# Layer norm of a graph layer: row sums as a second output of the add, squares on ScalarE

**Profile.** How to read it: one execution, slowest core, us unless ns; L and a number is a source line. 1 busy time by engine, 2 the same in 40 slices (tenths; PEclk the granted TensorE clock), 3 DMA queues, 4 the chain that set the end, 5 groups by cost and what they waited for, 6 DMA issues and landing times.

```text
span 518.0 us, 15120 instructions
## 1 busy us (share of the span) xinstructions
PE 431.0 (83%) x3338; PEld 404.2 (78%) x3338; DVE 315.4 (61%) x1015; ACT 99.6 (19%) x212; POOL 370.2 (71%) x399
## 2 busy tenths in 40 slices
PE   3789879878987988988887988988988988999873
PEld 1789869877877987877877878877978888889872
DVE  7466656765665555565665656565556656665486
ACT  6120220221121121121121111121111121120155
POOL 6777777777777777777777777777777777777212
PEclk9999999999999989999999989999889989999987
DMA  7534933333333333333333333333333333333006
GB/s 216 162 112 138 321 113 106 109 109 107 105 110 109 104 110 110 105 109 110 105 108 112 105 105 114 105 106 112 106 108 111 105 108 112 105 109 107 19 26 223
DMA packets 31875, 60.54 MB, mean 117 GB/s; under 512 B 8811, under 2 KB 19714, under 8 KB 31858
## 3 DMA queue, kind: packets, MB, share of 16 engines
q0 software_dynamic: 18240, 49.78, 33.2%
q1 hardware_dynamic: 12148, 9.81, 6.2%
q10 hardware_dynamic: 1470, 0.74, 0.5%
HBM read 57.11 MB, written 3.20 MB: 116 GB/s over the span
## 4 chain that ended last, share of the span: by engine, by line
PE 61%; DVE 10%; issue 9%; DVEq 8%; POOL 5%; DMA 2%; ACTq 2%; ACT 1%; SPq 0%; POOLq 0%
PE sums L843 33%; PE proj L807 27%; POOL rows L336 5%; DVEq L640 4%; DVE select L612 3%; DVE ring L618 2%; DVE ring L629 2%; ACTq L230 1%; DVE ring L631 1%; DVEq L629 1%; DMA single_rows<-in_x 1%; ACT z L518 1%; DMA rows<-in_x,staged 1%; DVE ln_stats L741 1%; DVEq L639 1%
## 5 line engine op out<-in xcount | busy, mean ns | idle before, releaser
L336 POOL DMA_INDIRECT rows<-in_x,staged x380 | 361.2, 950 | 117.2 <-issue 107.7
L843 PE MATMUL sums<-select,rows 128*128 128x128 f32 x1520 | 252.0, 292 | 65.2 <-DVE select L612 45.0
L843 PEld LDWEIGHTS sums<-select,rows 128*128 128x128 f32 x1520 | 208.0, 199 | 88.1 <-DVE select L612 45.8
L807 PE MATMUL proj<-ring,w_sb 128*128 (+1 forms) x1664 | 250.1, 281 | 0.0
L618 DVE TENSOR_TENSOR ring<-ring,sums 128x256 f32 x391 | 164.9, 422 | 135.6 <-PE sums L843 131.1
L807 PEld LDWEIGHTS proj<-ring,w_sb 128*128 128x128 f32 x1664 | 221.8, 198 | 0.1
L612 DVE TENSOR_SCALAR select<-lattice,key 128x128 f32<-128x128 f32 x391 | 125.2, 320 | 12.1 <-DVE ring L631 7.7
L412 ACT ACTIVATE staged<-source 128x4 int32 (+1 forms) x97 | 19.6, 203 | 251.5 <-PE sums L843 247.5
L467 ACT ACTIVATE ring<-zeros 128x2048 f32 (+1 forms) x23 | 43.9, 1910 | 0.0
L415 ACT ACTIVATE agg_t<-proj 128x128 f32 (+1 forms) x52 | 14.4, 277 | 148.0 <-issue 118.9
L629 DVE TENSOR_TENSOR ring<-ring (+1 forms) x24 | 10.2, 426 | 39.4 <-issue 39.4
(11 more groups left out here) (87 smaller groups left out, 75.1 us busy)
## 6 DMA issues: line engine op xcount, KB each, us to landing
single_rows<-in_x SPq DMA_DIRECT2D x880, 1.0 KB
single_rows<-in_x ACTq DMA_DIRECT2D x528, 1.0 KB
rows<-in_x,staged POOLq DMA_INDIRECT x380
z<-in_x SPq DMA_DIRECT2D x1, 3072.0 KB
w_sb<-in_L_gnn_weight SPq DMA_DIRECT2D x1, 2048.0 KB, 10.1
out<-z SPq DMA_DIRECT2D x3, 640.0 KB
out<-z SPq DMA_DIRECT2D x1, 512.0 KB
out<-z SPq DMA_DIRECT2D x1, 384.0 KB
```

The lines of the kernel that those rows point to most:

```text
L336: pool.indirect_dma_start(out=rows[0:edges, slot, :], out_offset=None, in_=x[:, :], in_offset=bass.IndirectOffsetOnAxis(ap=indices, axis=0 ...
L807: last = pe.matmul(proj[:, o, 0:P], w_sb[:, r, h, o * P:(o + 1) * P], ring[:, h, r, bass.ds(at, P)], start=(m == 0), stop=(m == STEPS // 2 ...
L843: last = pe.matmul(sums[:, k % SUM_SLOTS, half], rows[:, k, half] if period is None else single_rows[:, half], select[:, k % SEL_SLOTS, :, ...
```

**Starting point.**

- median of 3 runs: 520.06 us (519.42 to 520.18)
- the profiled execution's own time: 519.85 us
- its span in the profile: 518.0 us
- VectorE busy: 315.4 us (61%)
- ScalarE busy: 99.6 us (19%)
- GpSimd busy: 370.2 us (71%)
- statistics passes of the layer norm, VectorE, line 741: 25, from 495.02 to 512.7 us
- norms on ScalarE, line 518: 18
- norms on GpSimd, line 393: 5

**Reference program.**

```python
all_h = jnp.einsum('ni,rio->nro', h, weight)      # weight [8, 256, 256]
agg = jax.ops.segment_sum(all_h[src, rel], dst, num_segments=3125)
mean = jnp.mean(agg, axis=0)
var = jnp.mean(jnp.square(agg - mean), axis=0)
out = (agg - mean) * jax.lax.rsqrt(var + 1e-5) * gamma + beta
y = x + out
m = jnp.mean(y, axis=-1, keepdims=True)
v = jnp.var(y, axis=-1, keepdims=True)
return (y - m) / jnp.sqrt(v + 1e-5)
```

**Change tried.** For the tiles of sets 1 and 3 (5-9 and 15-18, nine tiles) VectorE adds x with an instruction that also gives the row's sum, and makes no statistics pass and no aggregation. ScalarE computes (sum - 256 z)^2 for these tiles, with the sum along the row as second output, and takes the root of it scaled by 1/256^3. These squares stand in ScalarE's program after the norms of the set before. The tiles that TensorE adds are now 1, 3, 10, 12, 14, 20, 21, 23 (eight instead of nine), and GpSimd norms ten tiles, 5-9 and 15-19, instead of five, so that ScalarE norms 13 instead of 18.

```diff
-PE_ADDS = (1, 3, 6, 8, 13, 14, 18, 20, 23)
-POOL_NORMS, DVE_NORMS = (12, 16, 17, 19, 21), (23, 24)
+SQUARE_SETS = (1, 3)
+PE_ADDS = (1, 3, 10, 12, 14, 20, 21, 23)
+POOL_NORMS, DVE_NORMS = (5, 6, 7, 8, 9, 15, 16, 17, 18, 19), (23, 24)
...
+        def measured(end):
+            return sum(t < end for t in range(TILES) if set_of(t) not in SQUARE_SETS)
...
             for g, (first, end) in enumerate(SETS):
-                act.wait_ge(ln_ready, end)
-                act.activation(ln_sd[:, first:end], ln[:, first:end, 1],
-                               ACT.Sqrt, bias=eps[:, 0:1]).then_inc(ln_sd_ready, 1)
+                if g in SQUARE_SETS:
+                    for t in range(first, end):
+                        act.wait_ge(z_ready, dve_adds.index(t) + 1 + ROW_SLOTS)
+                        act.activation(squares[:, t - first, :], z[:, t, :], ACT.Square, bias=ln[:, t, 0:1], scale=-float(DIM),
+                                       accum_out=ln_squares[:, t:t + 1]).then_inc(squared, 1)
+                    act.wait_ge(squared, end - measured(end))
+                    act.activation(ln_sd[:, first:end], ln_squares[:, first:end],
+                                   ACT.Sqrt, bias=eps[:, 0:1], scale=1.0 / DIM ** 3).then_inc(ln_sd_ready, 1)
+                else:
+                    act.wait_ge(ln_ready, measured(end))
+                    act.activation(ln_sd[:, first:end], ln[:, first:end, 1],
+                                   ACT.Sqrt, bias=eps[:, 0:1]).then_inc(ln_sd_ready, 1)
...
             def add_row(t):
                 dve.wait_ge(row_ready, t + 1)
-                if t not in PE_ADDS:
+                if set_of(t) in SQUARE_SETS:
+                    dve.scalar_tensor_tensor(z[:, t, :], z[:, t, :], 1.0, row_slot(t), ALU.mult, ALU.add,
+                                             accum_out=ln[:, t, 0:1]).then_inc(z_ready, 1)
+                elif t not in PE_ADDS:
                     dve.tensor_tensor(z[:, t, :], z[:, t, :], row_slot(t), ALU.add).then_inc(z_ready, 1)
 
             def row_stats(t):
+                if set_of(t) in SQUARE_SETS:
+                    return
...
             def aggregate(g):
-                dve.wait_ge(z_stats, SETS[g][1])
+                if g in SQUARE_SETS:
+                    return
+                dve.wait_ge(z_stats, measured(SETS[g][1]))
...
-                dve.scalar_tensor_tensor(ln_shift[:, part], ln[:, part, 0], -1.0, ln_rs[:, part],
+                dve.scalar_tensor_tensor(ln_shift[:, part], ln[:, part, 0], -1.0 / DIM if g in SQUARE_SETS else -1.0, ln_rs[:, part],
                                          ALU.mult, ALU.mult).then_inc(ln_shift_ready, 1)
```

More of the change, by code:

```diff
@@ L138, in build @@
         ln_sd = sb("ln_sd", [P, TILES])
+        squares = sb("squares", [P, GROUP, DIM])
+        ln_squares = sb("ln_squares", [P, TILES])
         ln_rs = sb("ln_rs", [P, TILES])
@@ L198, in build @@
         ln_shift_ready = sem("ln_shift_ready")
+        squared = sem("squared")
         normed, pool_normed, dve_normed = sem("normed"), sem("pool_normed"), sem("dve_normed")
```

**Effect.** New time over old: 1.0098, so slower.

The changed kernel took 524.52 us (median of 4 runs, 523.98 to 525.41) against 519.85 us for the kernel before on the same chip: a ratio of 1.0098, 95% interval 1.0079 to 1.0116. It is about 1% slower. Its profiled execution took 525.41 us, with a span of 523.5 us against 518.0.

The account below looks back on a forecast made before the run. Only the last 25 us were to change, bound by the in-order queues of VectorE and ScalarE. Last norms 4.7 us later plus 0.5 us for crowded stores gave 525.3 us, range 523.0 to 528.0.

Parts of the forecast that it names:

- The main cause: Reciprocal of set 1 on VectorE waits for ScalarE's root, behind five squares and set 0's five norms; VectorE idle some 3 us.
- The start times: VectorE's reciprocals of sets 1, 2 and 3 start at 506.0, 509.2 and 514.3 us, instead of 503.52, 506.81 and 509.62.
- The price of a square: On ScalarE, a square with a sum as second output costs about 0.5 us, estimated from the norm.
- The fear of 0.1 to 0.3 us more for each: High side: on ScalarE, reading out the sum may lengthen each square by that much, 1 to 2.5 us in all.
- the last stretch: From the reciprocal of set 3 to VectorE's last norms: 4.2 us, as before.
- the stores: At the end, GpSimd's nine row tiles come in two bursts, so the last stores crowd: 0.5 us more, an estimate.
- the fifth norm of set 2: On ScalarE between reciprocals of sets 2 and 3: one of five norms, together 2.4 us, ahead of four squares.
- what VectorE's saved work is worth: VectorE, last 25 us: nine passes and small aggregations go, one add comes; about 3.4 us saved by its work alone.
- The case for a faster kernel: Squares done before VectorE reaches the reciprocals, so the freed 3.4 us count whole: 516.7 us; chance of faster 0.05.

**Why the prediction was right, and where it was not.**

Predicted were 525.3 us, in a range of 523.0 to 528.0, with a chance of 0.92 for slower; measured were 524.52 us against 519.85, a ratio of 1.0098 (1.0079 to 1.0116).

**The main cause, as forecast.** The kernel became slower because ScalarE's nine squares were put on the path: a set's reciprocal on VectorE waits for the root, the root for the squares, and the squares stand in ScalarE's queue behind the norms of the set before. VectorE, in order, stood idle for 3.64 us ahead of the reciprocal of set 1 and for 3.68 us ahead of that of set 3. With the squares alone left out the kernel took 520.61 us, 3.9 us less, and the two gaps between reciprocals that the change had stretched, 6.05 and 5.27 us, fell to 3.44 and 3.17. With five of the norms moved from ScalarE to GpSimd and the squares kept, they fell to 4.57 and 4.29, just by the norms taken away: norms and squares add up on one chain. The squares waited for the norms ahead of them though their inputs were ready. The Trainium skill, in Perfetto Trace Analysis, section Tensor Engine Instruction (MATMUL, LD_WEIGHTS), calls the ACT, DVE and GpSimd execution queues strict FIFO. The trace agrees: the changed kernel's ScalarE began the first square at 503.22, right behind the fifth norm, though the last of the five sums had been read by VectorE at 501.23.

The squares are not the whole loss of 4.7 us. With the changed lists of tiles alone (which tiles TensorE adds and GpSimd norms) and all statistics passes kept, the kernel took 521.02 us, 1.2 us more than before. Squares 3.9, lists 1.2, less 0.4 for VectorE's lighter work, make up the 4.7.

**The start times.** The reciprocals of sets 1, 2 and 3 were forecast for 506.0, 509.2 and 514.3 us; they came at 506.21, 509.55 and 514.82. (The second was written 0.1 us low: 506.0 and the 3.3 us of before give 509.3.) The price of a square, taken from the norms as about 0.5 us, held: squares followed each other every 0.49 us, the 0.19 us read of the sum hidden half under the square itself and half under the next one. The fear of 0.1 to 0.3 us more for each did not come true.

**A step that failed: the last stretch.** From the reciprocal of set 3 to the last norms it was to take 4.2 us as before; it took 4.51. ScalarE now norms tile 21 as well as 20 ahead of the last root (1.02 us on the chain). The run with the new lists of tiles alone showed the same 4.51. Of what those lists cost, the sum held only the fifth norm of set 2.

**A step that failed: the stores.** The forecast added 0.5 us for stores that crowd at the end. From the last norms to the end it took 4.17 us before and 4.17 after, so this term is zero. It and the missing part of the stretch before it have opposite signs, which is partly why the total came so close: luck, not insight. The sum added 5.2 us; the spans of the two profiled executions differ by 5.5, the medians by 4.7.

**A step that failed: what VectorE's saved work is worth.** The case for a faster kernel, given little chance, said that the freed 3.4 us would count whole if the squares were done in time, for 516.7 us. With the squares left out altogether the kernel took 520.61 us, no faster than before. Already the five norms ahead of the root hold VectorE's reciprocal by 1.04 and 1.58 us. Between the runs with and without the nine statistics passes, both without squares and with the new lists, VectorE's busy time differed by 2.2 us and the median by 0.4. Before the change VectorE was busy for 8.79 of the 9 us from 499 to 508, and yet the chain that ended last already ran through ScalarE between the reciprocals of sets 1 and 3: five norms of set 1 (2.49 us) and four of set 2 (2.00 us). Between the reciprocals of sets 0 and 1 it had run through VectorE; without the squares, ScalarE's five norms (2.38 us) took that place at once.

**What is not settled.** How much of the loss is the order of ScalarE's work and how much its amount can't be split cleanly: with the squares ahead of the norms the kernel took 523.39 us, because the norms then came late for TensorE's adds, and these ran at a granted clock of 0.50 behind a stretch of little work, 4.2 us on the chain instead of 2.2. The profiled execution shows 5.4 us of loss behind the first reciprocal, the medians 4.7 in all; the executions without a trace may have differed in the stretch ahead, where the granted clock varies: from 493 to 496 us it was 0.83 in the profiled execution before and 0.58 in the one after, and from 496 to 499 us 0.60 and 0.85.

**What to carry to other kernels.**

Before work is moved from a busy engine to an idle one, follow who waits for the moved result, and what stands ahead of it in the queue of the idle engine: here 2.4 us of norms and 2.5 us of squares stood ahead of the root that a reciprocal waits for, on an engine that was 19% busy. A busy share near 100% in a stretch doesn't mean that relief there is time won: look at the chain that ended last, which here ran through the idle engine's norms before anything was changed. And a wait that is filled by issuing later work first only helps if that work is ready itself.

**What the runs showed of the hardware.**

A row sum as second output costs next to nothing beside the instruction that makes it. On VectorE the add of 128x256 with a sum shows as 0.41 us and a read of 0.08 us, in the timeline after:

```profile
498.36 0.41 DVE L754 SCALAR_TENSOR_TENSOR z<-z,sums 128x256 f32<-128x256 f32 x1
498.69 0.08 DVE L754 DVE_READ_ACCUMULATOR z<-z,sums 128x1 f32 x1
498.69 0.42 DVE L764 BATCH_NORM_STATS2 ln_stats<-z 128x6 f32<-128x256 f32 x1
```

The next instruction starts 0.33 us after the add, as behind a plain add; the read starts together with it. The Trainium skill, in Vector Engine (DVE) Microarchitecture Reference, section State that persists across instructions, names the accumulator and the separate instruction that reads it, and the rows show that instruction. On ScalarE the read takes 0.19 us, and squares start every 0.49 us against 0.45 to 0.49 for norms.

TensorE's clock fell in the middle of the stage when it had little to do: from 505 to 508 us in the changed kernel it was busy for 0.69 us, and from 508 to 511 the granted clock was 0.58. There it was off the path. Two experiments put TensorE's adds on the path at a clock of 0.50: the squares ahead of the norms, and VectorE's reciprocals later. In both, four matmuls took 1.06 instead of 0.61 us, and the work for tiles 21 to 23 took 4.2 instead of 2.2 us.
